# Combining stage: phi(q) in halves, rows normalised a group early, one more buffer for x and for the normalised rows

### What is the reference?

```python
y_tok = ybuf[idx, pos_g] * (prb * kept)[:, None]
y = jnp.nan_to_num(y, nan=0.0, posinf=10000.0, neginf=-10000.0)
x = x + y                                  # x2
xn = _layernorm(x, axis=-1)
hp = (xn @ W1.T).reshape(n, nh, nf)        # and its two sums with a_src, a_dst
q = _feature_map((xn @ wq + bq).reshape(b, l, NUM_HEADS, DEPTH))   # elu(q) + 1
```

### What does the change do?

PE no longer does the two halves of a group's phi(q) product together behind the group's last tile, but one behind the second and one behind the fourth tile of the next group. ACT takes each half by itself, and normalises group g+1 behind the second tile of group g. DVE joins, and SP stores, phi(q) of group g-3 where it was g-2. The buffers of x go from 4 to 5, those of the normalised rows from 3 to 4. The operations, their shapes and their number stay.

```diff
--- before.py
+++ after.py
@@ -1969,7 +1969,7 @@
 def combine_and_project(nc, T, C):
 
 
-    NX, NY, NL, NH = 4, 6, 3, 3
+    NX, NY, NL, NH = 5, 6, 4, 3
     with Stage(nc) as c:
         x1_t = sb(c, nc, "d_x1", [P, NX, J, D])
         yg_t = sb(c, nc, "d_yg", [P, NY, J, D])
@@ -2031,7 +2031,7 @@
 
             for g in range(NX):
                 load(g)
-            for g in range(G + 2):
+            for g in range(G + 3):
                 if g < G:
                     sp.wait_ge(S["x2"], g + 1)
                     sp.dma_start(rows(T["x2"], g), x1_t[:, g % NX]).then_inc(x2o[g % NX], 16)
@@ -2039,11 +2039,12 @@
                     store_xn(g - 1)
                 if 1 <= g and g - 1 + NX < G:
                     load(g - 1 + NX)
-                if g >= 2:
+                if 2 <= g <= G + 1:
                     store_hp(g - 2)
-                    sp.wait_ge(S["qt"], g - 1)
-                    sp.dma_start(T["pq"][(g - 2) * P:(g - 1) * P, :], q_t[:, g % 2].rearrange("p k n -> p (k n)"))\
-                        .then_inc(qo[g % 2], 16)
+                if g >= 3:
+                    sp.wait_ge(S["qt"], g - 2)
+                    sp.dma_start(T["pq"][(g - 3) * P:(g - 2) * P, :], q_t[:, (g - 3) % 2].rearrange("p k n -> p (k n)"))\
+                        .then_inc(qo[(g - 3) % 2], 16)
             for sems, n in ((x2o, NX), (xno, NL), (hpo, NH), (qo, 2)):
                 for b in range(n):
                     sp.wait_ge(sems[b], 16 * len(range(b, G, n)))
@@ -2095,6 +2096,12 @@
                     o = pe.transpose(pt[i % 2][:, k, :], xl_t[:, g % NL, j, k * P:(k + 1) * P], C["ident"][:, :])
                 o.then_inc(S["pt"], 1)
 
+            def query(g, n):
+                after(pe, S["qe"], KC * (g - 1) + n + 1)
+                for k in range(KC):
+                    o = pe.matmul(pq[n][:, :], wq[:, k, n * P:(n + 1) * P], tr_t[:, g % 2, k, :], start=(k == 0), stop=(k == KC - 1))
+                o.then_inc(S["mq"], 1)
+
             turn(0)
             for i in range(G * J):
                 if i + 1 < G * J:
@@ -2105,14 +2112,10 @@
                     o = pe.matmul(php[i % 4][:, 0:EW], tr_t[:, i // J % 2, k, i % J * P:(i % J + 1) * P], wh[:, k, :], start=(k == 0),
                                   stop=(k == KC - 1))
                 o.then_inc(S["mm"], 1)
-                if i % J == J - 1:
-                    g = i // J
-                    after(pe, S["qe"], g)
-                    for n in range(KC):
-                        for k in range(KC):
-                            o = pe.matmul(pq[n][:, :], wq[:, k, n * P:(n + 1) * P], tr_t[:, g % 2, k, :], start=(k == 0),
-                                          stop=(k == KC - 1))
-                    o.then_inc(S["mq"], 1)
+                if i % 2 == 1 and i >= J:
+                    query(i // J - 1, i % J // 2)
+            for n in range(KC):
+                query(G - 1, n)
 
         @block.scalar
         def _(act):
@@ -2125,13 +2128,11 @@
                     o = act.mul(yg_t[:, g % NY, j], yg_t[:, g % NY, j], C["w"][:, g * J + j:g * J + j + 1])
                 o.then_inc(S["z"], 1)
 
-            def queries(g):
-                act.wait_ge(S["mq"], g + 1)
+            def query(g, n):
+                act.wait_ge(S["mq"], KC * g + n + 1)
                 after(act, S["qt"], g)
-                for n in range(KC):
-                    act.activation(qe[:, n, :], pq[n][:, :], ACT.Exp, bias=bq[:, n:n + 1])
-                    o = act.activation(qr[:, n, :], pq[n][:, :], ACT.Relu, bias=bq[:, n:n + 1])
-                o.then_inc(S["qe"], 1)
+                act.activation(qe[:, n, :], pq[n][:, :], ACT.Exp, bias=bq[:, n:n + 1])
+                act.activation(qr[:, n, :], pq[n][:, :], ACT.Relu, bias=bq[:, n:n + 1]).then_inc(S["qe"], 1)
 
             def norm(g):
                 act.wait_ge(S["rs"], g + 1)
@@ -2144,7 +2145,7 @@
 
             def turned(i):
                 act.wait_ge(S["pt"], i + 1)
-                after(act, S["mq"], i // J - 1)
+                after(act, S["mq"], KC * (i // J - 1))
                 act.copy(tr_t[:, i // J % 2, :, i % J * P:(i % J + 1) * P], pt[i % 2][:, :, :]).then_inc(S["tr"], 1)
 
             def save(i):
@@ -2157,20 +2158,24 @@
 
             scale(0)
             scale(1)
-            for g in range(G + 1):
+            norm(0)
+            for g in range(G):
                 if g + 2 < G:
                     scale(g + 2)
-                if g > 0:
-                    for i in range(g * J - J, g * J):
-                        turned(i)
-                        if i > 0:
-                            save(i - 1)
-                        if i % J == 1 and g > 1:
-                            queries(g - 2)
-                if g < G:
-                    norm(g)
+                for i in range(g * J, g * J + J):
+                    turned(i)
+                    if i > 0:
+                        save(i - 1)
+                    if i % J == 0 and g > 1:
+                        query(g - 2, 1)
+                    if i % J == 2 and g > 0:
+                        query(g - 1, 0)
+                    if i % J == 1 and g + 1 < G:
+                        norm(g + 1)
             save(G * J - 1)
-            queries(G - 1)
+            query(G - 2, 1)
+            for n in range(KC):
+                query(G - 1, n)
 
         @block.vector
         def _(v):
@@ -2204,7 +2209,7 @@
                 step.then(v.tensor_scalar(ve[:, g % 2], mv[:, g % 2, :, 1], LN_EPS, None, ALU.add))
 
             def queries(g):
-                v.wait_ge(S["qe"], g + 1)
+                v.wait_ge(S["qe"], KC * g + KC)
                 after(v, qo[g % 2], 16 * (g // 2))
                 v.scalar_tensor_tensor(q_t[:, g % 2], qe[:, :, :], 1.0, qr[:, :, :], ALU.min, ALU.add).then_inc(S["qt"], 1)
 
@@ -2216,9 +2221,9 @@
             for g in range(G):
                 combine(g)
                 scales(g)
-                if g > 1:
-                    queries(g - 2)
-            for g in range(G - 2, G):
+                if g > 2:
+                    queries(g - 3)
+            for g in range(G - 3, G):
                 queries(g)
```

### What does the profiler show before the change?

The page is one execution under the profiler, slowest core; times in us unless marked ns, Lnnn a source line. Parts: engine busy times, 40 slices in busy tenths (PEclk is TensorE's granted clock), DMA queues, the critical chain, the costliest instruction groups (busy, mean ns, idle before and its releaser), DMA issues. The chain is left out here.

```text
span 5093.7 us, 52330 instructions
## 1 busy us (share of the span) xinstructions
PE 3429.9 (67%) x14533; PEld 2521.5 (50%) x14533; DVE 2866.9 (56%) x8193; ACT 1599.4 (31%) x3687; POOL 2017.8 (40%) x2037
## 2 busy tenths in 40 slices
PE   6866756649889996777769949956620001069998
PEld 5655545536656664444447738855520001046665
DVE  7889768831331224777749867767769983001010
ACT  2278723311221223555523313323320000022222
POOL 0076557777700003655457500076524413721111
PEclk9977778879999998888879969989965555579999
DMA  7799677741241224777657627688858863831111
GB/s 250 276 318 320 236 230 256 238 124 37 77 153 39 66 61 145 223 217 219 194 177 241 216 102 243 231 267 299 283 211 285 281 239 115 294 111 51 60 50 51
DMA packets 316873, 953.55 MB, mean 187 GB/s; under 512 B 69589, under 2 KB 116922, under 8 KB 303682
## 3 DMA queue, kind: packets, MB, share of 16 engines
q1 hardware_dynamic: 210930, 701.22, 39.6%
q0 software_dynamic: 100208, 222.99, 15.8%
q10 hardware_dynamic: 5472, 26.15, 1.2%
HBM read 495.24 MB, written 486.42 MB: 193 GB/s over the span
## 5 line engine op out<-in xcount | busy, mean ns | idle before, releaser
L1691 PE MATMUL m_py<-m_w,m_ht 128*112 128x256 f32 x1856 | 405.4, 379 | 0.0
L1675 PE MATMUL m_ph<-m_xt,m_w 128*128 128x448 f32 x928 | 367.5, 556 | 36.3 <-ACT m_xt L1724 28.1
L977 POOL DMA_INDIRECT e_msg<-t_z,k_lane_i x235 | 245.0, 1043 | 335.7 <-POOLq L90 227.2
L2058 POOL DMA_INDIRECT d_yg<-t_y,k_from x160 | 175.7, 1098 | 502.5 <-POOLq L90 454.0
L1691 PEld LDWEIGHTS m_py<-m_w,m_ht 128*112 128x112 f32 x1856 | 326.1, 177 | 69.9
L2521 PE MATMUL s_pc<-s_cnt,k_ones 128*128 128x1 f32 x66 | 19.3, 362 | 474.2 <-DVE s_cnt L2548 401.4
L1729 ACT ACTIVATE m_ht<-m_ph,m_b 128x448 f32<-128x448 f32 x224 | 133.3, 635 | 642.3 <-PE m_ph L1675 418.6
L1959 DVE TENSOR_TENSOR m_yt<-m_py,m_b 128x1024 f32<-128x1024 f32 x20 | 24.5, 1224 | 524.7 <-PE m_py L1891 524.7
L1748 DVE TENSOR_SCALAR m_ht<-m_ph,m_b 128x448 f32<-128x448 f32 x224 | 145.5, 680 | 296.6 <-PE m_ph L1675 294.9
L1098 POOL DMA_INDIRECT e_msg<-t_hp,k_src_pos x235 | 240.6, 1024 | 136.8 <-DVE e_run L1220 71.9
L1882 PE MATMUL m_ph<-m_xt,m_w 128*128 128x512 f32 x640 | 280.6, 597 | 6.5 <-DMA m_b<-in_ffn_b 6.5
(11 more groups left out here) (406 smaller groups left out, 8929.0 us busy)
## 6 DMA issues: line engine op xcount, KB each, us to landing
t_sums<-e_run SPq DMA_DIRECT2D x94, 660.0 KB, 3.5
t_sel<-g_row SPq DMA_DIRECT2D x40, 1028.0 KB
s_rows<-t_sel SPq DMA_DIRECT2D x40, 1028.0 KB, 7.2
f_s<-t_sums SPq DMA_DIRECT2D x47, 660.0 KB
t_hp<-f_hp SPq DMA_DIRECT2D x47, 645.0 KB
t_sums<-e_run SPq DMA_DIRECT2D x47, 645.0 KB, 5.7
t_slots<-h_blank ACTq DMA_DIRECT2D x38, 672.0 KB
m_xe<-t_slots SPq DMA_DIRECT2D x56, 448.0 KB
```

Of the source, the lines that this page charges most:

```text
L977: pool.indirect_dma_start(msg[:, i % NM, :], None, table, bass.IndirectOffsetOnAxis(ap=C["lane_i"][:, i, 0:1], axis=0)).then_inc(g_in[i % ...
L1675: i = pe.matmul(ph[f % 2][:, 0:NW], w1[:, k, c_, f * P:(f + 1) * P], xt[:, c_, :], start=(c_ == 0), stop=(c_ == KC - 1))
L1691: i = pe.matmul(py[b][0:R, j, :], ht[:, b, f, j * R:(j + 1) * R], w2[:, k, f, :], start=(f == 0), stop=(f == FC - 1))
L2058: pool.indirect_dma_start(yg_t[:, g % NY, j, :], None, T["y"], bass.IndirectOffsetOnAxis(ap=C["from"][:, g * J + j:g * J + j + 1], axis=0))\
```

### What were the times without the change?

| what | value |
|---|---|
| time, median of 3 | 5101.95 us |
| time of the profiled execution | 5095.46 us |
| its span in the trace | 5093.7 us |
| TensorE clock granted over the span | 0.837 |
| PE matmul busy | 3429.9 us (67%) |
| DVE busy | 2866.9 us (56%) |
| ACT busy | 1599.4 us (31%) |
| POOL busy | 2017.8 us (40%) |
| DMA moved | 953.55 MB, 187 GB/s |

### What was predicted before the run?

The prediction took DVE (11.5 us a group), with GpSimd, PE and DMA near, as the bound: period 11.8 us from 14.3, 2.5 us x 39 groups = 97 us less, less a few for drain: 5010 us, 8 in 10 within 4988 to 5045.

### Did it help?

| | before | after |
|---|---|---|
| median, us | 5100.83 | 4979.26 |
| range of 4 runs, us | 5097.03 to 5102.65 | 4966.73 to 4983.08 |
| span of the profiled execution, us | 5093.7 | 4975.4 |
| granted clock over the span | 0.837 | 0.849 |
| first to last copy_predicated of the stage, over 39 | 14.14 us | 11.24 us |

The account below looks back on a forecast made before the run.

Parts of the forecast that it names:

- The undivided phi(q) block holds ScalarE (ACT), and this sets the period: Combining stage before: PE's 4.88 us block of eight matmuls delays a transpose; ACT waits 164.3 us over 41 waits; period 14.3 us.
- What goes is waiting; no operation is added: Combining stage: no instruction is added, so the saving is waiting, including DVE's wait for Relu, 3.0 us a group.
- a mixed clock: PE, kernel before: the 4.88 us of a group's eight phi(q) matmuls were read at a clock of mixed speed.
- less if it idles less: PE after the change: needs 10.1 us a group at clock 0.86, and less if it idles less; no size given.
- DVE is then the longest, 11.5 us a group: DVE after the change: 10.3 us from first operation to end of the shift, plus 1.2 for q, longest of all.
- ACT's wait shrinks to a few tenths per half: ACT after the change: its wait for PE's transpose, 164.3 us over 41 waits before, shrinks to a few tenths per half.
- GpSimd needs 10.8 us, PE 10.1 us or less, DMA share 0.90: Per group after the change: GpSimd 8.4 us plus eight gaps of 0.30, PE 10.1 us at clock 0.86, DMA share from 0.74.
- With four resources this near each other I take 11.8 us: Combining stage: period taken as 11.8 us because DVE, PE, GpSimd and DMA are close; 2.5 us x 39 groups saves 97 us.
- less a few for the longer drain: End of the combining stage: a longer drain takes a few us off the 97 us saved, giving 5010 us.
- The way to the other side: Turns of the combining stage: starved PE needs 17.4 us, 39 x 3.1 us more, 5223 us; slower was given 0.03.

### Why the gain came, and was larger than predicted

**The main cause of the gain is TensorE's clock, in the order that the kernel had before.** In the combining stage before the change PE stood idle once a group for 2.44 us, waiting for ScalarE to normalise the next rows. Behind that wait the granted clock was 0.50 for about 4 us of each 14.14 us, and in this time ran the phi(q) products in front of a transpose that ScalarE waited for, up to 5.2 us. After the change the longest wait of PE in the steady part is 1.8 us, and the clock reads 0.96 to 1.00 in stretches of 100 us there. The kernel before with nothing but ten idle-time transposes of the identity added on PE kept the clock at 1.00 and took 5017.1 us, 83.6 us less than the kernel before beside it, against 121.6 us for the whole change. The period of a group went 14.14 us before, 12.38 us with the filling, 11.24 us with the change: 1.76 of 2.90 us, three fifths, are to be had by the clock alone and 1.14 us are left for the new order, with DVE's lag and the buffers in it.

Neither part keeps the clock up by itself. The changed kernel with the normalising put back behind the four tiles left PE idle for 2.75 us, the clock in the window was 0.88 and the time 5057.5 us; with phi(q) put back into one block it was idle for 3.67 us at another place, clock 0.88, 5059.9 us. The clock is not all that is missing in the latter: its three groups in which the clock did not fall lasted 12.78 us, where the others had 13.3 to 13.5 us. The former with ten transposes of the identity added took 5010.3 us at clock 1.00.

The clock is why so much waiting was there to be removed. It is not why the forecast was short: the forecast already took all of that waiting off and VectorE (DVE) as the next limit, and DVE is what sets the new period. What the forecast had too high was that period, 11.8 us for 11.24 us, and the drain behind it.

The Trainium skill, page "TensorE: Matmul & The Clock Gate", section "What's actually happening", says that the clock has two states, 1.2 and 2.4 GHz, set by how busy PE has been recently. The traces agree on the two states: 0.50 and 1.00 in the 2 us windows, with mixed values only where a window holds a change of state.

Point by point:

- *The undivided phi(q) block holds ScalarE (ACT), and this sets the period.* Right as far as it goes, but half the story: at full clock the same undivided block lasts 3.60 us instead of 4.88 us, and ACT's longest wait for it is 3.0 us instead of 5.2 us.
- *What goes is waiting; no operation is added.* Right in what one sees on ACT and DVE. But more than half of what the change saved, 1.76 of 2.90 us a group, could be had by keeping the clock up. The prediction named "a mixed clock" and "less if it idles less", and put no number on either in its sum.
- *DVE is then the longest, 11.5 us a group.* Right. It ran 11.35 us a group without a gap, 11.24 us as a mean because the first three groups have no phi(q) to join. With one operation of 1.23 us taken from DVE, a group took 10.0 us wherever the scatters did not hold up ACT; nine groups of 13.5 us and more, held up by them, kept the mean at 10.92 us. With half of GpSimd's scatters taken away the time ratio stayed at 0.9758.
- *ACT's wait shrinks to a few tenths per half.* Wrong in size, 52.1 us over 37 waits are 1.4 us a group. It costs nothing, since ACT goes on to wait for DVE (75.0 us over 40 waits) and DVE never waits for ACT in the steady part.
- *GpSimd needs 10.8 us, PE 10.1 us or less, DMA share 0.90.* GpSimd's scatters rose from a mean of 1.015 to 1.229 us and its gathers fell from 1.099 to 0.983 us, so 4 x 2.212 + 8 x 0.30 = 11.2 us: nearly as full as DVE, but not ahead of it. PE took 79.06 us in 100 us, 9.0 us a group. The DMA share was 0.85, and no wait for a plain load or store appeared in the steady part.
- ***With four resources this near each other I take 11.8 us*, 97 us less, and *less a few for the longer drain*.** This step failed. The four resources did not hold each other up: the longest, DVE, ran at its own pace, and nothing made it wait in the steady part. Of the 0.56 us too much, 0.3 us was the allowance for how near the others are, and 0.26 us was DVE's own sum, 11.5 us where the mean was 11.24 us. 11.24 instead of 11.8 us, from 14.14 instead of 14.3 us, gives 39 x 2.90 = 113 us where 97 us were forecast, and the drain became 5.2 us shorter instead of some 5 us longer: from DVE's last copy_predicated (one a group) to its last join of phi(q) it took 28.5 us where it took 33.7 us. Why it is shorter no run separates. With that the predicted saving of 92 us becomes 92 + 16 + 10 = 118 us, the difference of the spans, and the time fell below the range of 4988 to 5045 us.
- *The way to the other side: normalising inside the turns makes ACT wait for DVE, PE starves and its clock stays at half.* The first half came: ACT waits for DVE before normalising, 55.4 us over 32 waits between 2040 and 2400 us. But PE's longest wait was 1.8 us, and the clock fell only four times between 2040 and 2430 us. Where it fell, DVE's next group came no later, 11.3 to 11.4 us as elsewhere.

What stays open: how much the new order brings if the clock fell in every group, as no kernel was run so. The 1.76 and 1.14 us are a split in one direction, clock first, order second. The other direction may look different, since single stretches at half clock cost the changed kernel nothing. Open too is what DVE's reading of phi(q) a group later brings by itself.

### What carries over to other kernels?

Where the granted clock of a stage is below 1.00, cut one period of it into windows of 2 us and look at what PE did ahead of the low ones: a wait of 2.44 us once a period made this kernel pay 1.76 us a group behind it, and ten transposes that nobody reads gave 83.6 us where the whole change gave 121.6 us. When two parts of a reordering each bring a third of what both bring, look for a state that both have to hold. Where one engine is the longest and never waits in the new order, its own sum is the first estimate of the period; here an allowance of 0.3 us a group for how near the others are was too much. And look at the groups one by one before a mean period is read: 10.92 us was 10.0 us with nine groups of 13.5 us and more in it.

### What did the runs show of the hardware?

Filling about half of PE's wait of 2.44 us was enough. In the kernel before, 1.25 us of transposes left waits of 1.35 and 1.72 us a period and the clock at 1.00, where waits of 2.44 us and more left it at 0.85 to 0.90 as a mean. But the longest wait does not decide it alone. In the changed kernel the clock fell behind waits of 1.46 and 0.32 us at 2070 us, and stayed at 1.00 behind waits of 1.46 and 0.31 us at 2092 us. With phi(q) in one block and the normalising early, PE waited 3.67 us in every group, and in three groups the clock did not fall.

GpSimd's issues did not simply grow longer with how full DVE is. The scatter's mean rose from 1.015 to 1.229 us by the change, with single ones of 1.53 us beside DVE operations, while the gather's fell from 1.099 to 0.983 us. With half of the scatters taken away and DVE as full as before (94.77 us of 100), the scatter's mean was 1.009 us and the gather's 1.182 us. The Trainium skill, page "SBUF — State Buffer", section "SBUF: two separate sides", says that DVE and GpSimd share a port pair that one of them holds for a whole instruction. This would fit, but no run here separates it from other causes.
